# Recurrent layer: the low half of the state formed column by column, the whole state written once at the end of the step

## The chip, the cores and the metric

The program runs on one core of a Trainium2 chip. The metric is the device time of one execution in microseconds (us), the median over the runs of a kernel. Five engines work side by side: PE (TensorE, the matmuls; its weight loads are shown apart as PEld), DVE (VectorE), ACT (ScalarE), POOL (GpSimd) and SP (SyncE, DMA issue). They order each other by semaphores alone.

## The reference, cut to what matters

The program is a two-layer graph network over 1250 nodes with 512 features. The piece that the change touches is the feed-forward stage of the first layer, an LSTM that walks the 1250 nodes one after the other with a batch of one:

```python
combined = jnp.concatenate((x_t, h_prev), axis=1)
f_t = jax.nn.sigmoid(combined @ W_f + b_f)
i_t = jax.nn.sigmoid(combined @ W_i + b_i)
c_tilde = jnp.tanh(combined @ W_c + b_c)
c_t = f_t * c_prev + i_t * c_tilde
o_t = jax.nn.sigmoid(combined @ W_o + b_o)
h_t = o_t * jnp.tanh(c_t)
```

`x_t @ W` is known ahead for all nodes. `h_prev @ W` is a product of one vector of 512 with a matrix of 512 by 2048, and each step needs the result of the one before.

## The kernel before, in words

`rows_and_lstm` runs the recurrence, while in the first part of it the same engines also prepare the rows of later nodes, 256 at a time (`CHUNKS` is 5), between the steps. Each engine has its own program, and the order in it is the order in which the code calls the helpers. Nothing reorders it at run time.

The state `h` lies with 128 features to a column, in four columns (512 features). In the tile `hp` every column is held as two half-precision numbers, a high part at place 30 and a low part at place 31, whose sum is the state to about single precision. `par` is the parity of the step: two copies of `hp` are used in turn. Columns 0 and 1 are half q = 0 of the state, columns 2 and 3 half q = 1.

PE, `step` at L1624: `rows(par, q, k)` at L1607 multiplies column k of the state into half q of the gates, 16 matmuls in groups of four. `hp` is the operand that LDWEIGHTS loads, and the weights `w16` stream past it. PE waits for `s_h[0]` (columns 0 and 1 ready), runs three calls of `rows` (48 matmuls) that need only these columns, waits for `s_h[1]` (columns 2 and 3), and runs the other five (80 matmuls). Then come 12 matmuls into `l_spare` that nobody reads (L1621, 4 of them in a step that is busy with rows).

DVE, `step` at L1899, in its order: transpose gates of half 0 out of PSUM (`to_columns`, L1860), add them up (`add_up`, L1866), transpose half 1, form the terms of the new cell for half 0 (`cell_terms`, L1872), the output gate of half 0 (`open_gate`, L1877), add up half 1, the new cell of half 0 (`cell_sum`, L1883), the terms of half 1, then

```python
high(t, par, 0)
cell_sum(t, 1)
low(t, par, 0)
open_gate(t, 1)
high(t, par, 1)
low(t, par, 1)
```

`high` (L1886) waits for the tanh of the cell (`s_tcell`) and for the output gate (`s_open`). It issues two products `go * tc`: one written in half precision as the high part in `hp` (L1890), and one in single precision into `full` (L1891), which signals `s_full[q]`. `low` (L1893) waits for `s_full[q]`, subtracts the high part from `full` (L1896) and signals `s_h[q]`, for which PE waits.

ACT, `step` at L1733: tanh of the gates of both halves (L1736), tanh of the cells of both halves (L1741), the input terms of the next step laid out (L1724), and, after `s_full[1]`, the whole state copied from `full` into the output tile (L1746).

Of the kernel before, what the change touches and what calls it, by code (L numbers as in the profile page):

```python
# [11 lines left out]
ALU = mybir.AluOpType  # L12
# [5 lines left out]
N = 1250  # L18
# [1381 lines left out]
def on_act(i):  # L1400
    return (i < WO or i - LNF in (2, 3, 11, 12) or i - LNL in (2, 3)
            or (FF1 <= i < FF2 or i >= XIN) and i % 2 == 1)
# [21 lines left out]
def rows_and_lstm(g, d, x, h, acc, wo_w2, w1, columns, late, spare_rows, spare_column, scale, h_scale):  # L1424
# [7 lines left out]
    with ExitStack() as s0:  # L1432
        def sb(name, shape, dt=F32):
            return s0.enter_context(nc.sbuf_tensor(name, shape, dt))

        def sem(name):
            return s0.enter_context(g.semaphore(f"l_{name}"))
# [4 lines left out]
        hp = sb("l_hp", [P, 2, KC, 2 * SPREAD], F16)  # L1442
        z = sb("l_z", [P, 2, 8])
        th = sb("l_th", [P, KC, GATES + 1])
        terms = sb("l_terms", [P, KC, 2])
        go = sb("l_go", [P, KC])
        tc = sb("l_tc", [P, KC])
        full = sb("l_full", [P, 2, KC])
# [26 lines left out]
        def pair(name):  # L1475
            return [sem(f"{name}{q}") for q in range(2)]

        s_gates, s_turned, s_sum, s_tanh, s_terms, s_open, s_cell, s_tcell, s_full, s_h = [
            pair(n) for n in ("gates", "turned", "sum", "tanh", "terms", "open", "cell", "tcell", "full", "h")]
        s_kept, s_input, s_clean = sem("kept"), sem("input"), sem("clean")  # L1480
        row_pe, row_act, row_dve = sem("row_pe"), sem("row_act"), sem("row_dve")
        s_divided, s_high, s_packed, s_scaled, wx_in, w2_in = (sem("divided"), sem("high"), sem("packed"),
                                                        sem("scaled"), sem("wx_in"), sem("w2_in"))
# [12 lines left out]
        def packing(k, gate_n):  # L1496

            v = wh[:, k, :, :].rearrange("p a n -> p (a n)").rearrange(
                "p (a q r) -> p a q r", q=GATES, r=32)[:, :, gate_n, :]
            o = w16[:, :, k, :, :].rearrange("p a j (b q r) -> p a (j b) q r", q=GATES, r=32)[:, :, :, gate_n, :]  # L1500
            return v, o, scale[:, 0:1] if gate_n < 3 else scale[:, 1:2]
# [23 lines left out]
        def _(pe):  # L1525
# [81 lines left out]
            def rows(par, q, k, first=False, signal=None):  # L1607
                for half in range(2):
                    for v in range(2):
                        for j in range(4):  # L1610
                            mm = pe.matmul(banks[par][q][32 * j:32 * j + 32, 0:128],  # L1611
                                           hp[:, par, k, 30 - 30 * v:62 - 30 * v],
                                           w16[:, half, k, j, 256 * q + 128 * v:256 * q + 128 * v + 128],
                                           start=first and half == 0 and v == 0,
                                           stop=k == KC - 1 and half == 1 and v == 1)
                if signal is not None:
                    mm.then_inc(signal, 1)

            def unread(k):
                for j in range(4):  # L1620
                    pe.matmul(spare[32 * j:32 * j + 2, 0:512], w16[:, 0, k, j, 0:2], w16[:, 0, k, j, :],  # L1621
                              start=True, stop=True)

            def step(t, par, busy=False):  # L1624
                pe.wait_ge(s_h[0], t + 1)
                rows(par, 0, 0, first=True)
                rows(par, 0, 1)
                rows(par, 1, 0, first=True)
                pe.wait_ge(s_h[1], t + 1)
                rows(par, 0, 2)  # L1630
                rows(par, 0, 3, signal=s_gates[0])
                rows(par, 1, 1)
                rows(par, 1, 2)
                rows(par, 1, 3, signal=s_gates[1])
                unread(0)
                if not busy:
                    unread(1)
                    unread(2)
# [46 lines left out]
        def _(act):  # L1685
# [37 lines left out]
            def lay_input(row, par):  # L1723
                act.activation(turn[:, par, :, :, 0:34:33].rearrange("p q g v -> p q v g"),  # L1724
                               row.rearrange("p (g q v) a -> p (a q) v g", g=GATES, q=2),
                               ACT.Copy).then_inc(s_input, 1)
# [6 lines left out]
            def step(t, par, row, c=0, i=None):  # L1733
                for q in range(2):
                    act.wait_ge(s_sum[q], t + 1)
                    act.activation(th[:, 2 * q:2 * q + 2, 1:],  # L1736
                                   z[:, q, :].rearrange("p (j m) -> p j m", m=GATES), ACT.Tanh,
                                   scale=2.0 ** -Z_BITS).then_inc(s_tanh[q], 1)
                for q in range(2):
                    act.wait_ge(s_cell[q], t + 1)  # L1740
                    act.activation(tc[:, 2 * q:2 * q + 2], th[:, 2 * q:2 * q + 2, 0], ACT.Tanh,  # L1741
                                   scale=0.5).then_inc(s_tcell[q], 1)
                lay_input(row, 1 - par)
                act.wait_ge(s_full[1], t + 1)
                column = slice(t, t + 1) if isinstance(t, int) else bass.ds(t, 1)
                act.activation(h[:, :, column].rearrange("p j a -> p (j a)"), full[:, par, :],  # L1746
                               ACT.Copy).then_inc(s_kept, 1)
                if i is not None and on_act(i):
                    rows_step(c, i)

            act.preload_act_table(ACT.Tanh)
            for i in range(STEPS):
                if on_act(i):
                    rows_step(0, i)
                if WO <= i < WO + M16:
                    v, o, s = packing(*divmod(i - WO, GATES))
# [24 lines left out]
        def _(dve):  # L1781
# [74 lines left out]
            def to_columns(t, par, q):  # L1856
                dve.wait_ge(s_gates[q], t + 1)
                if q == 0:
                    dve.wait_ge(s_input, t + 1)
                dve.transpose(turn[:, par, q, :, 1:33],  # L1860
                              banks[par][q][:, 0:128].rearrange("p (m r) -> p m r", r=32)).then_inc(s_turned[q], 1)

            def add_up(t, par, q):
                dve.wait_ge(s_turned[q], t + 1)
                three = turn[:, par, q, :, :].rearrange("p g (v e) -> p v g e", e=SPREAD)[:, :, :, 0:3]
                dve.tensor_reduce(z[:, q, :].rearrange("p (v g) -> p v g", g=GATES), three, AX.X,  # L1866
                                  ALU.add).then_inc(s_sum[q], 1)

            def cell_terms(t, q):
                two = slice(2 * q, 2 * q + 2)  # L1870
                dve.wait_ge(s_tanh[q], t + 1)
                dve.scalar_tensor_tensor(terms[:, two, :], th[:, two, 1:3], 1.0, th[:, two, 0:GATES + 1:GATES],  # L1872
                                         ALU.add, ALU.mult).then_inc(s_terms[q], 1)
# [12 lines left out]
            def high(t, par, q):  # L1886
                two = slice(2 * q, 2 * q + 2)
                dve.wait_ge(s_tcell[q], t + 1)
                dve.wait_ge(s_open[q], t + 1)
                dve.tensor_tensor(hp[:, 1 - par, two, 30], go[:, two], tc[:, two], ALU.mult)  # L1890
                dve.tensor_tensor(full[:, par, two], go[:, two], tc[:, two], ALU.mult).then_inc(s_full[q], 1)  # L1891

            def low(t, par, q):  # L1893
                two = slice(2 * q, 2 * q + 2)
                dve.wait_ge(s_full[q], t + 1)
                dve.tensor_tensor(hp[:, 1 - par, two, 31], full[:, par, two], hp[:, 1 - par, two, 30],  # L1896
                                  ALU.subtract).then_inc(s_h[q], 1)

            def step(t, par, c=0, i=None):  # L1899
                to_columns(t, par, 0)  # L1900
                add_up(t, par, 0)
                to_columns(t, par, 1)
                cell_terms(t, 0)
                open_gate(t, 0)
                add_up(t, par, 1)
                cell_sum(t, 0)
                cell_terms(t, 1)
                high(t, par, 0)
                cell_sum(t, 1)
                low(t, par, 0)  # L1910
                open_gate(t, 1)
                high(t, par, 1)
                low(t, par, 1)
                if i is not None and on_dve(i):
                    rows_step(c, i)

# [9 lines left out]
            for i in range(STEPS):  # L1926
                if on_dve(i):
                    rows_step(0, i)
                if WO <= i < WO + M16:
                    v, o, s = packing(*divmod(i - WO, GATES))  # L1930
# [9 lines left out]
            g.link(dve, dve.memset(th[:, :, :], 0.0))  # L1940
            dve.memset(turn[:, :, :, :, :], 0.0).then_inc(s_clean, 1)
            g.link(dve, dve.memset(hp[:, 1, :, :], 0.0))
            dve.memset(hp[:, 0, 0:2, :], 0.0).then_inc(s_h[0], 1)
            dve.memset(hp[:, 0, 2:4, :], 0.0).then_inc(s_h[1], 1)
            for c in range(1, CHUNKS):
                a = (c - 1) * W
                for t in range(a - 2 if a else 0, a):
# [8 lines left out]
            with dve.Fori(a + W, N, 2) as t:  # L1956
                step(t, 0)
                step(t + 1, 1)
            dve.wait_ge(s_h[1], N + 1)
            dve.wait_ge(s_kept, N)  # L1960
            dve.scalar_tensor_tensor(x[:, :, 0:N], h[:, :, 0:N], h_scale[:, 1:2], x[:, :, 0:N], ALU.mult, ALU.add)

# [520 lines left out]
```

## Time and profile before

| what | value |
|---|---|
| runs of the kernel | 6790.67 us median of three (6790.51 to 6796.21) |
| profiled execution | 6798.07 us |
| its span, first to last instruction | 6796.3 us |
| busy share PE, PEld, DVE, ACT, POOL | 79%, 54%, 57%, 28%, 10% |
| mean granted TensorE clock | 0.959 |
| the recurrence (L1611, first to last start) | 1332.7 to 5699.2 us |

The profiled execution is 7.4 us longer than the median run. A row of a group has the line, the engine, the operation, the tiles (out <- in) with their shapes and the count, then after the first bar the busy time in us and the mean duration of one in ns, then after the second bar the engine's idle time just before these instructions in us and what ended it. A row of the timeline has the start in us from the start of the span, the duration in us, and the same names. Durations of instructions that follow each other on one engine may overlap.

### The profile page before, as it was taken

To read this page: it belongs to the slowest core of one execution; us is meant where nothing else is said; L and a number is where in the kernel's file an instruction comes from. 1 tells how busy PE (TensorE), PEld (TensorE's weight loads), DVE (VectorE), ACT (ScalarE), POOL (GpSimd) and SP (SyncE) were. 2 spreads that over 40 slices of the span, in tenths; PEclk is the share of its full clock that TensorE was granted. 3 is DMA by queue.
4 is the path that set the end of the run, shared out by engine and by line. 5 is a ranking of instruction groups with operands and counts; after the bars stand their busy time and mean duration, and the time that the engine had idled before them with its cause. 6 is when DMAs were issued, how large, how long until landed. Compare 5 with 4: busy or idle time off the path is not lost. (4 is left out here: it accounts for less than half of the span.)

```text
span 6796.3 us, 407849 instructions
## 1 busy us (share of the span) xinstructions
PE 5343.8 (79%) x179409; PEld 3649.1 (54%) x179409; DVE 3855.9 (57%) x22435; ACT 1916.3 (28%) x8979; POOL 676.5 (10%) x716
## 2 busy tenths in 40 slices
PE   1688947788777888777887778877777777977798
PEld 1343424566555666555665566655555555543445
DVE  6408856466666666666666666666666665662112
ACT  1111058433333333333333333333333332101011
POOL 0635435000000000000000000000000000530000
PEclk7899979999999999999999999999999999997799
DMA  2225455200000000000000000000000001220100
GB/s 76 87 56 148 128 146 155 70 27 29 3 0 0 18 29 14 0 0 9 27 25 0 0 7 28 25 0 0 0 0 0 0 0 42 82 56 25 50 0 16
DMA packets 165412, 234.35 MB, mean 34 GB/s; under 512 B 89741, under 2 KB 128269, under 8 KB 161050
## 3 DMA queue, kind: packets, MB, share of 16 engines
q0 software_dynamic: 41952, 116.33, 6.2%
q1 hardware_dynamic: 123066, 112.80, 5.3%
q8 instruction: 243, 3.98, 0.2%
q14 instruction: 151, 1.24, 0.1%
HBM read 216.51 MB, written 12.55 MB: 34 GB/s over the span
## 5 line engine op out<-in xcount | busy, mean ns | idle before, releaser
L1611 PE MATMUL l_bank<-l_w,l_hp 128*32 128x128 f16 x160000 | 2497.5, 220 | 832.0 <-DVE l_hp L1896 784.1
L1611 PEld LDWEIGHTS l_bank<-l_w,l_hp 128*32 128x32 f16 x160000 | 2258.1, 97 | 1446.6 <-DVE l_hp L1896 1372.5
L1860 DVE STREAM_TRANSPOSE agg<-l_bank 128x128 f32<-128x128 f32 x2500 | 792.5, 317 | 1213.8 <-PE l_bank L1611 1045.9
L1736 ACT ACTIVATE l_th<-l_z 128x8 f32<-128x8 f32 x2500 | 523.7, 209 | 2191.1 <-DVE l_z L1866 2191.1
L1621 PE MATMUL l_spare<-l_w 128*2 128x512 f16 x12312 | 889.0, 379 | 18.1 <-issue 18.1
L2081 POOL DMA_INDIRECT ga_rows<-r_table,dst_t x176 | 166.8, 948 | 4672.0 <-DMA r_table<-c_r 4546.2
L1741 ACT ACTIVATE l_tc<-l_th 128x2 f32<-128x2 f32 x2500 | 490.7, 196 | 466.3 <-DVE l_th L1883 466.3
L1872 DVE SCALAR_TENSOR_TENSOR l_terms<-l_th 128x4 f32<-128x4 f32 x2500 | 357.4, 143 | 256.5 <-ACT l_th L1736 256.5
L1890 DVE TENSOR_TENSOR l_hp<-l_go,l_tc 128x2 f16<-128x2 f32 x2500 | 421.9, 169 | 132.2 <-ACT l_tc L1741 1.4
L1866 DVE TENSOR_REDUCE l_z<-agg 128x8 f32<-128x24 f32 x2500 | 447.3, 179 | 42.6
L1896 DVE TENSOR_TENSOR l_hp<-l_full,l_hp 128x2 f16<-128x2 f32 x2500 | 422.3, 169 | 44.1 <-DVE l_full L1891 0.6
L1891 DVE TENSOR_TENSOR l_full<-l_go,l_tc 128x2 f32<-128x2 f32 x2500 | 386.1, 154 | 1.3 <-issue 1.3
L1883 DVE SCALAR_TENSOR_TENSOR l_th<-l_terms 128x2 f32<-128x2 f32 x2500 | 385.0, 154 | 1.1 <-issue 1.1
L1877 DVE SCALAR_TENSOR_TENSOR l_go<-l_th,l_half_h 128x2 f32<-128x2 f32 x2500 | 379.8, 152 | 0.1
L1746 ACT ACTIVATE xn<-l_full 128x4 f32 (+1 forms) x1250 | 261.6, 209 | 313.9 <-DVE l_full L1891 313.8
L1621 PEld LDWEIGHTS l_spare<-l_w 128*2 128x2 f16 x12312 | 260.4, 84 | 131.3 <-issue 22.7
L1289 PE MATMUL at_bank<-at_rows,at_onehot 128*128 128x512 f32 x352 | 211.0, 684 | 104.8 <-DVE at_rows L1262 62.8
L1724 ACT ACTIVATE agg<-l_xp 128x16 f32 (+1 forms) x1251 | 279.0, 223 | 0.2 <-issue 0.2
L2396 DVE TENSOR_TENSOR e_masked<-e_h,e_m_all 128x512 f32<-128x512 f32 (+1 forms) x72 | 40.0, 597 | 321.8 <-PE e_h L2352 321.8
L2367 PE MATMUL e_y<-e_hid,e_w 128*128 128x512 f32 (+1 forms) x576 | 220.7, 538 | 0.0
L1554 PE MATMUL l_row_bank<-l_xp,w 128*128 128x256 f32 x704 | 197.7, 407 | 19.6 <-ACT l_xp L1703 10.3
L931 PE MATMUL sm_q_bank<-q_sb,sm_spread 128*128 x352 | 183.6, 631 | 21.6 <-DVE sm_k_rows L1035 18.9
(432 smaller groups left out, 5127.1 us busy)
## 6 DMA issues: line engine op xcount, KB each, us to landing
w<-in_g_W SPq DMA_DIRECT2D x128, 128.0 KB, 2.1
w<-in_l_Wx SPq DMA_DIRECT2D x128, 128.0 KB, 2.1
keys<-in_src_by_tile SPq DMA_DIRECT2D x7, 1344.0 KB, 6.7
e_w<-in_e_W SPq DMA_DIRECT2D x2, 4096.0 KB
wh<-in_l_Wh SPq DMA_DIRECT2D x1, 4096.0 KB, 17.7
late<-in_l_Wh SPq DMA_DIRECT2D x1, 4096.0 KB, 19.0
late<-in_l_Wx SPq DMA_DIRECT2D x1, 4096.0 KB, 12.9
w<-in_g_Wo SPq DMA_DIRECT2D x32, 128.0 KB, 2.3
```

The lines of the kernel that those rows point to most:

```text
L1611: mm = pe.matmul(banks[par][q][32 * j:32 * j + 32, 0:128], hp[:, par, k, 30 - 30 * v:62 - 30 * v], w16[:, half, k, j, 256 * q + 128 * v:25 ...
L1621: pe.matmul(spare[32 * j:32 * j + 2, 0:512], w16[:, 0, k, j, 0:2], w16[:, 0, k, j, :], start=True, stop=True)
L1736: act.activation(th[:, 2 * q:2 * q + 2, 1:], z[:, q, :].rearrange("p (j m) -> p j m", m=GATES), ACT.Tanh, scale=2.0 ** -Z_BITS).then_inc(s ...
L1741: act.activation(tc[:, 2 * q:2 * q + 2], th[:, 2 * q:2 * q + 2, 0], ACT.Tanh, scale=0.5).then_inc(s_tcell[q], 1)
L1860: dve.transpose(turn[:, par, q, :, 1:33], banks[par][q][:, 0:128].rearrange("p (m r) -> p m r", r=32)).then_inc(s_turned[q], 1)
L1866: dve.tensor_reduce(z[:, q, :].rearrange("p (v g) -> p v g", g=GATES), three, AX.X, ALU.add).then_inc(s_sum[q], 1)
L1872: dve.scalar_tensor_tensor(terms[:, two, :], th[:, two, 1:3], 1.0, th[:, two, 0:GATES + 1:GATES], ALU.add, ALU.mult).then_inc(s_terms[q], 1)
L1877: dve.scalar_tensor_tensor(go[:, two], th[:, two, 3], 1.0, half_h[:, :], ALU.add, ALU.mult).then_inc(s_open[q], 1)
L1883: dve.scalar_tensor_tensor(th[:, two, 0], terms[:, two, 0], 0.5, terms[:, two, 1], ALU.mult, ALU.add).then_inc(s_cell[q], 1)
L1890: dve.tensor_tensor(hp[:, 1 - par, two, 30], go[:, two], tc[:, two], ALU.mult)
L1891: dve.tensor_tensor(full[:, par, two], go[:, two], tc[:, two], ALU.mult).then_inc(s_full[q], 1)
L1896: dve.tensor_tensor(hp[:, 1 - par, two, 31], full[:, par, two], hp[:, 1 - par, two, 30], ALU.subtract).then_inc(s_h[q], 1)
```

## The change

`low` no longer reads `full`. It is called for one column at a time and computes `tc * go - high`, with `scalar_tensor_tensor`: `tc` is the tensor, the column of `go` is its scalar operand (one number to a partition, read from memory), and the high part is the second tensor. It waits for a new semaphore `s_half[q]`, which the high part signals. `high` issues one instruction instead of two. The single-precision product for the output moves to a new function `keep`, one instruction of four columns at the end of the step, with one semaphore `s_full` instead of two. `s_h[q]` now counts columns, two to a step, and PE waits once more: for the first column ahead of the first 16 matmuls and for the second ahead of the next 32.

```diff
             def step(t, par, busy=False):
-                pe.wait_ge(s_h[0], t + 1)
+                pe.wait_ge(s_h[0], t * 2 + 1)
                 rows(par, 0, 0, first=True)
+                pe.wait_ge(s_h[0], t * 2 + 2)
                 rows(par, 0, 1)
                 rows(par, 1, 0, first=True)
-                pe.wait_ge(s_h[1], t + 1)
+                pe.wait_ge(s_h[1], t * 2 + 2)
...
-                act.wait_ge(s_full[1], t + 1)
+                act.wait_ge(s_full, t + 1)
...
                 dve.wait_ge(s_tcell[q], t + 1)
                 dve.wait_ge(s_open[q], t + 1)
-                dve.tensor_tensor(hp[:, 1 - par, two, 30], go[:, two], tc[:, two], ALU.mult)
-                dve.tensor_tensor(full[:, par, two], go[:, two], tc[:, two], ALU.mult).then_inc(s_full[q], 1)
-
-            def low(t, par, q):
-                two = slice(2 * q, 2 * q + 2)
-                dve.wait_ge(s_full[q], t + 1)
-                dve.tensor_tensor(hp[:, 1 - par, two, 31], full[:, par, two], hp[:, 1 - par, two, 30],
-                                  ALU.subtract).then_inc(s_h[q], 1)
+                dve.tensor_tensor(hp[:, 1 - par, two, 30], go[:, two], tc[:, two], ALU.mult).then_inc(s_half[q], 1)
+
+            def low(t, par, q, v):
+                one = slice(2 * q + v, 2 * q + v + 1)
+                dve.wait_ge(s_half[q], t + 1)
+                dve.scalar_tensor_tensor(hp[:, 1 - par, one, 31], tc[:, one], go[:, one], hp[:, 1 - par, one, 30],
+                                         ALU.mult, ALU.subtract).then_inc(s_h[q], 1)
+
+            def keep(t, par):
+                dve.tensor_tensor(full[:, par, :], go[:, :], tc[:, :], ALU.mult).then_inc(s_full, 1)
...
                 high(t, par, 0)
                 cell_sum(t, 1)
-                low(t, par, 0)
+                low(t, par, 0, 0)
+                low(t, par, 0, 1)
                 open_gate(t, 1)
                 high(t, par, 1)
-                low(t, par, 1)
+                low(t, par, 1, 0)
+                low(t, par, 1, 1)
+                keep(t, par)
```

The rest of the diff adapts the clearing of `hp` ahead of the first step and the last wait to the new counts.

How the end of a step stands on DVE before, from the terms of half 1 on (L1872 is `cell_terms`, L1890 and L1891 are `high`, L1883 `cell_sum`, L1896 `low`, L1877 `open_gate`, L1860 the first transpose of the next step):

```order
L1872 SCALAR_TENSOR_TENSOR l_terms<-l_th 128x4
L1890 TENSOR_TENSOR l_hp<-l_go,l_tc 128x2
L1891 TENSOR_TENSOR l_full<-l_go,l_tc 128x2
L1883 SCALAR_TENSOR_TENSOR l_th<-l_terms 128x2
L1896 TENSOR_TENSOR l_hp<-l_full,l_hp 128x2
L1877 SCALAR_TENSOR_TENSOR l_go<-l_th,l_half_h 128x2
L1890 TENSOR_TENSOR l_hp<-l_go,l_tc 128x2
L1891 TENSOR_TENSOR l_full<-l_go,l_tc 128x2
L1896 TENSOR_TENSOR l_hp<-l_full,l_hp 128x2
```

The same place in the changed program, where `high` is L1891, `low` L1896, `keep` L1900, and the lines of the other helpers are one higher than before:

```order
L1873 SCALAR_TENSOR_TENSOR l_terms<-l_th 128x4
L1891 TENSOR_TENSOR l_hp<-l_go,l_tc 128x2
L1884 SCALAR_TENSOR_TENSOR l_th<-l_terms 128x2
L1896 SCALAR_TENSOR_TENSOR l_hp<-l_tc,l_go,l_hp 128x1 x2
L1878 SCALAR_TENSOR_TENSOR l_go<-l_th,l_half_h 128x2
L1891 TENSOR_TENSOR l_hp<-l_go,l_tc 128x2
L1896 SCALAR_TENSOR_TENSOR l_hp<-l_tc,l_go,l_hp 128x1 x2
L1900 TENSOR_TENSOR l_full<-l_go,l_tc 128x4
```

Between `high` of half 0 and `high` of half 1 there stood four instructions (the write of `full`, `cell_sum`, `low`, `open_gate`). Now there stand four as well, two of them the one-column `low`; behind `high` of half 1 there stood two and now stand three.

On PE a step before, with the waits (the names in brackets are old names of semaphores that are used again here: st_z_done is `s_h[0]`, st_summed is `s_h[1]`):

```order
L1611 MATMUL l_bank<-l_w,l_hp 32x128 [waits st_z_done]
L1611 MATMUL l_bank<-l_w,l_hp 32x128 x47
L1611 MATMUL l_bank<-l_w,l_hp 32x128 [waits st_summed]
L1611 MATMUL l_bank<-l_w,l_hp 32x128 x79
L1621 MATMUL l_spare<-l_w 2x512 x12
```

The same step in the changed program:

```order
L1611 MATMUL l_bank<-l_w,l_hp 32x128 [waits st_z_done]
L1611 MATMUL l_bank<-l_w,l_hp 32x128 x15
L1611 MATMUL l_bank<-l_w,l_hp 32x128 [waits st_z_done]
L1611 MATMUL l_bank<-l_w,l_hp 32x128 x31
L1611 MATMUL l_bank<-l_w,l_hp 32x128 [waits st_summed]
L1611 MATMUL l_bank<-l_w,l_hp 32x128 x79
```

The matmuls and their order are the same. A second wait for half 0 stands ahead of the 17th, and the wait for half 1 still stands ahead of the 49th.

## Rows read from the trace of the kernel before

**Rows 1.** Busy time by engine in the recurrence; the last four columns are clock and DMA.

```profile
1332.00:5700.00 4368.00, 3508.79 (x173624) 2670.37 (x173624) 2700.34 (x20215) 1397.08 (x7673) 0.00 (x0) 1.00 0.03 9
```

**Rows 2.** The group of the recurrent matmuls, and their idle time by releaser (us, times).

```profile
L1611 PE MATMUL l_bank<-l_w,l_hp 128*32 128x128 f16 x160000 | 2497.5, 220 | 832.0 <-DVE l_hp L1896 784.1
...
  issue: 115.3, 213
```

**Rows 3.** Timeline of one undisturbed step, from the second transpose on.

```profile
5003.28 0.21 ACT L1736 ACTIVATE l_th<-l_z 128x8 f32<-128x8 f32 x1 [1.25 <-DVE l_z L1866]
...
5003.39 0.32 DVE L1860 STREAM_TRANSPOSE agg<-l_bank 128x128 f32<-128x128 f32 x1
...
5004.07 0.19 ACT L1741 ACTIVATE l_tc<-l_th 128x2 f32<-128x2 f32 x1
5004.19 0.17 DVE L1872 SCALAR_TENSOR_TENSOR l_terms<-l_th 128x4 f32<-128x4 f32 x1 [0.20 <-ACT l_th L1736]
5004.29 0.17 DVE L1890 TENSOR_TENSOR l_hp<-l_go,l_tc 128x2 f16<-128x2 f32 x1
5004.36 0.15 DVE L1891 TENSOR_TENSOR l_full<-l_go,l_tc 128x2 f32<-128x2 f32 x1
5004.44 0.15 DVE L1883 SCALAR_TENSOR_TENSOR l_th<-l_terms 128x2 f32<-128x2 f32 x1
5004.55 0.17 DVE L1896 TENSOR_TENSOR l_hp<-l_full,l_hp 128x2 f16<-128x2 f32 x1
5004.62 0.20 ACT L1741 ACTIVATE l_tc<-l_th 128x2 f32<-128x2 f32 x1 [0.37 <-DVE l_th L1883]
5004.63 0.15 DVE L1877 SCALAR_TENSOR_TENSOR l_go<-l_th,l_half_h 128x2 f32<-128x2 f32 x1
...
5004.77 0.79 PEld L1611 LDWEIGHTS l_bank<-l_w,l_hp 128*32 128x32 f16 x56 [1.30 <-DVE l_hp L1896]
5004.78 0.91 PE L1611 MATMUL l_bank<-l_w,l_hp 128*32 128x128 f16 x52 [0.80 <-DVE l_hp L1896]
5004.89 0.17 DVE L1890 TENSOR_TENSOR l_hp<-l_go,l_tc 128x2 f16<-128x2 f32 x1
...
5005.16 0.17 DVE L1896 TENSOR_TENSOR l_hp<-l_full,l_hp 128x2 f16<-128x2 f32 x1
```

**Rows 4.** Weight loads started in windows from 5004.77 to 5004.945, 5005.395 and 5005.41.

```profile
5004.77 0.23 PEld L1611 LDWEIGHTS l_bank<-l_w,l_hp 128*32 128x32 f16 x16 [1.30 <-DVE l_hp L1896]
...
5004.77 0.68 PEld L1611 LDWEIGHTS l_bank<-l_w,l_hp 128*32 128x32 f16 x48 [1.30 <-DVE l_hp L1896]
...
5004.77 0.73 PEld L1611 LDWEIGHTS l_bank<-l_w,l_hp 128*32 128x32 f16 x50 [1.30 <-DVE l_hp L1896]
```

**Rows 5.** DVE groups: two of the step, and two with 512 elements.

```profile
L1890 DVE TENSOR_TENSOR l_hp<-l_go,l_tc 128x2 f16<-128x2 f32 x2500 | 421.9, 169 | 132.2 <-ACT l_tc L1741 1.4 <-issue 0.6
L1891 DVE TENSOR_TENSOR l_full<-l_go,l_tc 128x2 f32<-128x2 f32 x2500 | 386.1, 154 | 1.3 <-issue 1.3
...
L1932 DVE SCALAR_TENSOR_TENSOR l_w<-late,l_scale,l_w 128x512 f16<-128x512 f32 x16 | 11.6, 746 | 3.5 <-ACT l_w L1757 3.5
...
L2208 DVE SCALAR_TENSOR_TENSOR a_k<-a_k,ga_k_low 128x512 f32<-128x512 f32 x10 | 6.8, 682 | 0.0
```

**Rows 6.** Timelines of DVE where one instruction follows another at once.

```profile
1241.49 1.41 DVE L1932 SCALAR_TENSOR_TENSOR l_w<-late,l_scale,l_w 128x512 f16<-128x512 f32 x2
1242.81 0.69 DVE L1798 TENSOR_TENSOR l_xp<-edge,l_stat 128x512 f32<-128x512 f32 x1
...
1263.33 0.43 DVE L1831 SCALAR_TENSOR_TENSOR l_xp<-edge,l_xp 128x256 f32<-128x256 f32 x1 [6.21 <-ACT l_xp L1715]
1263.68 0.42 DVE L1835 TENSOR_TENSOR x<-x,edge 128x256 f32<-128x256 f32 x1
...
1279.22 0.48 DVE L1844 SCALAR_TENSOR_TENSOR x<-l_row_bank,columns,x 128x256 f32<-128x256 f32 x1 [1.24 <-PE l_row_bank L1554]
1279.62 0.68 DVE L1851 TENSOR_TENSOR agg<-agg,pos_i 128x512 f32<-128x512 f32 x1
```

More of the change, by code:

```diff
@@ L1476, in pair @@
             return [sem(f"{name}{q}") for q in range(2)]
-        s_gates, s_turned, s_sum, s_tanh, s_terms, s_open, s_cell, s_tcell, s_full, s_h = [
-            pair(n) for n in ("gates", "turned", "sum", "tanh", "terms", "open", "cell", "tcell", "full", "h")]
-        s_kept, s_input, s_clean = sem("kept"), sem("input"), sem("clean")
+        s_gates, s_turned, s_sum, s_tanh, s_terms, s_open, s_cell, s_tcell, s_half, s_h = [
+            pair(n) for n in ("gates", "turned", "sum", "tanh", "terms", "open", "cell", "tcell", "half", "h")]
+        s_full, s_kept, s_input, s_clean = sem("full"), sem("kept"), sem("input"), sem("clean")
         row_pe, row_act, row_dve = sem("row_pe"), sem("row_act"), sem("row_dve")
@@ L1942, in _ @@
             g.link(dve, dve.memset(hp[:, 1, :, :], 0.0))
-            dve.memset(hp[:, 0, 0:2, :], 0.0).then_inc(s_h[0], 1)
-            dve.memset(hp[:, 0, 2:4, :], 0.0).then_inc(s_h[1], 1)
+            for q in range(2):
+                for j in (2 * q, 2 * q + 1):
+                    dve.memset(hp[:, 0, j, :], 0.0).then_inc(s_h[q], 1)
             for c in range(1, CHUNKS):
@@ L1958, in _ @@
                 step(t + 1, 1)
-            dve.wait_ge(s_h[1], N + 1)
+            dve.wait_ge(s_h[1], 2 * N + 2)
             dve.wait_ge(s_kept, N)
```

## The prediction, as put on record before the result

> **What bounds the kernel now.** I read the table of busy time first. The recurrence fills 4368 us, with PE busy for 3509, DVE for 2700, and a granted TensorE clock of 1.00, which is the 2.4 GHz level [rows 1]. No engine is full, so a chain through several engines sets the time. The groups say which: PE stood idle for 784 us ahead of the recurrent matmuls, waiting for `low` (L1896) [rows 2]. So the last wait of a step is PE's wait for the state. The timeline of one step gives the chain that closes the loop: second transpose at 5003.39, tanh of cell half 0 at 5004.07, `high` of half 0 at 5004.29, the write of `full` at 5004.36, `low` of half 0 at 5004.55, first weight load at 5004.77 [rows 3]. All 1250 steps have it (2500 of L1890, two to a step [rows 5]). A change of 0.01 us in this chain is 12.5 us of time.
>
> There is a second chain beside it. PE works through 48 matmuls on half 0 before it needs half 1. The 49th weight load starts at 5005.40: 48 have started by 5005.395 and 50 by 5005.41 [rows 4]. `low` of half 1 starts at 5005.16 and ends at 5005.33 [rows 3]. From `low` to PE it takes 0.05 us (5004.55 + 0.169 = 4.72, load at 4.77 [rows 3, 5]), so half 1 is ready at 5005.38. **The second chain has 0.02 us to spare.** That is the reading on which the forecast rests.
>
> **Durations I use.** Times below count from the start of `high` of half 0 (5004.29 = 0).
>
> - From the end of a DVE instruction to one that waits for its result: `full` starts at 0.07 and `low` at 0.26, 0.19 later, of which 0.154 is the operation [rows 3, 5]. That leaves 0.036.
> - From `open_gate` of half 1 to `high` of half 1: 5004.63 to 5004.89, 0.26 start to start [rows 3]. The tanh that `high` also waits for ends at 5004.82, 0.07 ahead, whereas for half 0 it ended at 5004.26 and `high` followed 0.03 later. So `open_gate` is what half 1 waits for, and its place in DVE's order counts.
> - A small DVE instruction occupies DVE for 0.07 to 0.08 until the next may start (5004.29, 5004.36, 5004.44 [rows 3]), though it lasts 0.154 to 0.169.
> - The new operation, one column with a scalar operand from memory, doesn't occur in the recurrence. Its nearest row is L1932: the same operation with such an operand and half-precision output, 746 ns for 512 elements. L2208 has the same number without that operand and in single precision: 682. Half precision accounts for 169 - 154 = 15 [rows 5], so the operand costs about 0.05 us. It also holds the engine: two of L1932 take 1241.49 to 1242.81, 0.66 each. L1831, 256 elements without the operand, hands on after 0.35, and 256 more elements add 0.682 - 0.43 = 0.25, so 0.60 without it. L1844, 256 elements with it, lasts 0.48 and hands on after 0.40, against 0.43 and 0.35 [rows 6]. All say 0.05, and the resolution allows 0.04 to 0.06. I take 0.05: the new `low` lasts 0.217 and holds DVE for 0.13. The bound below is no cost at all, as a one-column operation might show.
>
> **The change part by part.**
>
> *Half 0.* Removed: the write of `full` and the wait for it. `low` of column 0 waits for `high` itself: 0.169 + 0.036 = 0.205, where it stood at 0.26. `cell_sum` between them is not in the way: its terms are ready at 5004.19 + 0.165 + 0.036 = 0.10, and with 0.07 of DVE time it is past at 0.17. But the new `low` lasts 0.217 and ends at 0.42; the old one ended at 0.43. PE's first load moves from 0.48 to 0.47. **The gain at the head of the step is 0.01 us.** Column 1 follows at 0.335, ends at 0.55, is seen at 0.60; PE needs it for the 17th load, at 0.47 + 0.18 = 0.65 (16 have started by 5004.945 [rows 4]). The added wait on PE is covered, and a covered wait is free: the one ahead of the 49th load is such a wait now.
>
> *Half 1.* `open_gate` of half 1 comes behind two instructions that each hold DVE for 0.13: 0.205 + 0.26 = 0.465, where it stood at 0.34. `high` of half 1 moves to 0.725 (was 0.60). The two `low` start at 0.725 + 0.205 = 0.93 and 1.06; the last ends at 1.28 (was 1.04), and the 49th weight load can start at 1.33. PE would reach it at 0.47 + 0.63 = 1.10. **So PE stops in the middle of its matmuls, for 0.23 us.** About 0.04 comes back: at the head of a step the first matmul follows its load by 0.01 [rows 3], while in the stream a load runs a group of four ahead of its matmuls, 0.63/12 = 0.05, and this lead is not needed after a stop. I take 0.19, and 0.23 as the other end.
>
> *Sum.* 0.19 - 0.01, with the rounding of the readings 0.17 us to a step, times 1250 = 212 us. Everything behind the 49th matmul (the gates, both transposes, the tanh) moves by that amount.
>
> Against it: PE also idles for reasons of instruction issue, 213 times for 115 us [rows 2]. Where that falls into the first 48 of 128 matmuls, the new wait hides in it: 213 x 48/128 = 80 steps, 14 us.
>
> *`keep` and the output copy.* `keep` holds DVE behind the last `low`, from 1.19 to 1.34. The next transposes come over 0.5 us later, and the chain waits for neither it nor the ACT copy: ACT idles for 1.25 us ahead of the next tanh [rows 3]. Cost: nothing in a plain step. If that cover is gone, as in a few dozen steps with long row work on DVE or ACT behind it, at most 0.3 us each; I put 3 us. Memory traffic and the number of matmuls don't change.
>
> **212 - 14 + 3 = 201 us more.** Against the profiled execution (6798.07) this is 6999; the median run is 7.4 below the profiled one, which makes 6992. I round to 6990.
>
> The Trainium skill (Perfetto Trace Analysis, section Optimizing Scalar/DVE Operations) says that where the vector engine is not saturated but causes bubbles elsewhere, breaking up instructions may let work finish sooner. By that rule alone PE could start on the first column earlier, and the time would fall by the 38 us of the first rival below. The rows here speak against it: the split leaves the fixed part of each operation (0.169 us for two columns) and adds an operand of 0.05 [rows 5, 6].
>
> **The rivals.**
>
> 1. *Faster: the operand costs nothing for one column.* Then `low` lasts 0.168 and holds DVE for 0.07: column 0 ends at 0.375, first load 0.425 (0.055 earlier), `open_gate` at 0.36, `high` of half 1 at 0.62, last `low` from 0.90 to 1.07, ready at 1.12 against 1.055 for the 49th load; with the 0.04 back PE stops for 0.025. Net 0.03 less, 38 us: 6753. The price enters four times (three times as time that DVE is held or as duration behind half 1, once at the head), so the net is four times the price less 0.03, and it turns at a price of 0.01. For it: no row has so small an operation. Against it: the price is the same at 256 and 512 elements, so it is no matter of size [rows 5, 6].
> 2. *No change: the operand lengthens the operation but doesn't hold DVE.* Then the head gains 0.01, the last `low` starts at 0.90 and ends at 1.12, ready at 1.17 against 1.10; less 0.04 that is 0.03, net 0.01 to 0.02: some 15 us, about 6805. Against it: the hand-over of 0.40 against 0.35, and 0.66 against 0.60 [rows 6].
> 3. *Slower still: nothing comes back after the stop, and the operand costs 0.06.* Net 0.17 + 0.04 + 0.04 = 0.25, 312 us, less the same 11: 7092.
>
> That the edit would not do what it says is excluded by the order of instructions.
>
> **How the numbers follow.** The forecast with its own bounds (price 0.04 to 0.06, 0.13 to 0.21 net, and 0.04 more without the return) covers 6940 to 7090 and gets 0.77. Rival 1 gets 0.08, rival 2 gets 0.07, a price between those of the forecast and of rival 2 gets 0.05 (6800 to 6940), rival 3 and beyond 0.03. To hold eight in ten I go a little below the forecast's own low end: 6920 to 7090. A measurement of this kernel can tell 0.2% (14 us) from no change. Faster by more has rival 1: 0.08. Within it lies most of rival 2: 0.06. Slower has the rest: 0.86.
>
> **What the profile after would show.** The one-column `low`: near 215 ns, and 0.13 from one to the next. `high` of half 1 near 0.72 after `high` of half 0. A gap in the weight loads ahead of the 49th in every step, ended by the `low` of half 1, near 0.2; the idle time of PE ahead of L1611 grows by that. The first load at 0.47. I am wrong if the loads run on without a gap, if the new `low` lasts 170 ns, or if a gap opens ahead of the 17th load.

## The result, and the profile after

The changed kernel takes 7001.36 us (median), the one before 6791.44 in the same comparison: a ratio of 1.0308, with a 95% interval of 1.0296 to 1.0319. The forecast was 6990 with a range of 6920 to 7090. The profiled execution of the changed kernel has a span of 7001.2 us, 204.9 more than the one before.

The recurrent matmuls run from 1332.8 to 5901.5 us, 4568.7 against 4366.5 before, so 202 of the 205 us lie in the recurrence. These are the timeline rows of one plain step of the changed kernel (start, duration, engine, line; `high` is L1891, `cell_sum` L1884, `low` L1896, `open_gate` L1878, `keep` L1900), and the first row of the next step:

```profile
5101.21 0.17 DVE L1891 TENSOR_TENSOR l_hp<-l_go,l_tc 128x2 f16<-128x2 f32 x1
5101.31 0.16 DVE L1884 SCALAR_TENSOR_TENSOR l_th<-l_terms 128x2 f32<-128x2 f32 x1
5101.41 0.35 DVE L1896 SCALAR_TENSOR_TENSOR l_hp<-l_tc,l_go,l_hp 128x1 f16<-128x1 f32 x2
...
5101.68 0.15 DVE L1878 SCALAR_TENSOR_TENSOR l_go<-l_th,l_half_h 128x2 f32<-128x2 f32 x1
5101.68 0.68 PEld L1611 LDWEIGHTS l_bank<-l_w,l_hp 128*32 128x32 f16 x48 [1.29 <-DVE l_hp L1896]
5101.69 2.16 PE L1611 MATMUL l_bank<-l_w,l_hp 128*32 128x128 f16 x128 [0.78 <-DVE l_hp L1896]
5101.93 0.17 DVE L1891 TENSOR_TENSOR l_hp<-l_go,l_tc 128x2 f16<-128x2 f32 x1
5102.14 0.35 DVE L1896 SCALAR_TENSOR_TENSOR l_hp<-l_tc,l_go,l_hp 128x1 f16<-128x1 f32 x2
5102.41 0.15 DVE L1900 TENSOR_TENSOR l_full<-l_go,l_tc 128x4 f32<-128x4 f32 x1
5102.54 1.13 PEld L1611 LDWEIGHTS l_bank<-l_w,l_hp 128*32 128x32 f16 x80 [0.18 <-DVE l_hp L1896]
...
5104.80 0.17 DVE L1891 TENSOR_TENSOR l_hp<-l_go,l_tc 128x2 f16<-128x2 f32 x1
```

The weight loads are what to look at. Before, all of a step ran in one piece [rows 3, 4]. Now they come as 48 and 80, with an idle stretch of 0.18 us between them that `low` ends. From the start of `high` of half 0, the first load comes at 0.47 (0.48 before), `open_gate` of half 1 at 0.47 (0.34), `high` of half 1 at 0.72 (0.60), the 49th load at 1.33 (1.11). The step is 3.59 us long. Before it was 3.41, from this row of its timeline to the 5004.29 of [rows 3]:

```profile
5000.88 0.17 DVE L1890 TENSOR_TENSOR l_hp<-l_go,l_tc 128x2 f16<-128x2 f32 x1
```

The groups of the changed kernel that answer to [rows 2, 5] (busy us, mean ns, then idle us and its releaser), and ahead of them the weight loads of the kernel before:

```profile
L1611 PEld LDWEIGHTS l_bank<-l_w,l_hp 128*32 128x32 f16 x160000 | 2258.1, 97 | 1446.6 <-DVE l_hp L1896 1372.5 <-issue 71.1
```

```profile
L1611 PE MATMUL l_bank<-l_w,l_hp 128*32 128x128 f16 x160000 | 2710.0, 220 | 820.9 <-DVE l_hp L1896 772.9
L1611 PEld LDWEIGHTS l_bank<-l_w,l_hp 128*32 128x32 f16 x160000 | 2269.4, 97 | 1637.0 <-DVE l_hp L1896 1575.7
...
L1896 DVE SCALAR_TENSOR_TENSOR l_hp<-l_tc,l_go,l_hp 128x1 f16<-128x1 f32 x5000 | 882.6, 219 | 44.8 <-issue 0.5
```

PE's idle time ahead of these matmuls did not grow: it fell from 784 to 773 us. Its busy time grew, by 212 us, with the same matmuls at the same mean of 220 ns. The stop lies within what the profile counts as busy, because the ends of matmuls are modelled and a matmul of 0.22 that is still under way covers a gap of 0.18. It shows in the weight loads, not in the matmuls: their idle time until `low` grew from 1372.5 to 1575.7 us, by 203, as much as the recurrence. The granted clock over the recurrence is 1.00 (2.4 GHz) in both kernels: [rows 1], and after

```profile
1332.00:5902.00 4570.00, 3722.52 (x173621) 2682.36 (x173624) 3093.73 (x21460) 1398.14 (x7673) 0.00 (x0) 1.00 0.03 9
```

### The profile page after: what moved, and what is told of

Same layout as the page of the kernel before. It is cut to its first block and busy times, and to the rows that moved or that the text cites. A ratio compares the mean times of both kernels' runs of the same rounds, so it can differ in the third digit from the quotient of the medians.

```text
span 7001.2 us, 410223 instructions
## 1 busy us (share of the span) xinstructions
PE 5560.8 (79%) x179409; PEld 3660.9 (52%) x179409; DVE 4250.4 (61%) x23687; ACT 1916.9 (27%) x8979; POOL 677.8 (10%) x716
## 5 line engine op out<-in xcount | busy, mean ns | idle before, releaser
L1611 PE MATMUL l_bank<-l_w,l_hp 128*32 128x128 f16 x160000 | 2710.0, 220 | 820.9 <-DVE l_hp L1896 772.9
L1611 PEld LDWEIGHTS l_bank<-l_w,l_hp 128*32 128x32 f16 x160000 | 2269.4, 97 | 1637.0 <-DVE l_hp L1896 1575.7
L1896 DVE SCALAR_TENSOR_TENSOR l_hp<-l_tc,l_go,l_hp 128x1 f16<-128x1 f32 x5000 | 882.6, 219 | 44.8 <-issue 0.5
L1891 DVE TENSOR_TENSOR l_hp<-l_go,l_tc 128x2 f16<-128x2 f32 x2500 | 421.6, 169 | 133.3 <-issue 2.2
L1884 DVE SCALAR_TENSOR_TENSOR l_th<-l_terms 128x2 f32<-128x2 f32 x2500 | 394.1, 158 | 0.6 <-issue 0.6
L1878 DVE SCALAR_TENSOR_TENSOR l_go<-l_th,l_half_h 128x2 f32<-128x2 f32 x2500 | 380.4, 152 | 0.0
L1900 DVE TENSOR_TENSOR l_full<-l_go,l_tc 128x4 f32<-128x4 f32 x1250 | 194.4, 156 | 0.0
```

Source lines behind the costliest of these rows:

```text
L1611: mm = pe.matmul(banks[par][q][32 * j:32 * j + 32, 0:128], hp[:, par, k, 30 - 30 * v:62 - 30 * v], w16[:, half, k, j, 256 * q + 128 * v:25 ...
L1878: dve.scalar_tensor_tensor(go[:, two], th[:, two, 3], 1.0, half_h[:, :], ALU.add, ALU.mult).then_inc(s_open[q], 1)
L1884: dve.scalar_tensor_tensor(th[:, two, 0], terms[:, two, 0], 0.5, terms[:, two, 1], ALU.mult, ALU.add).then_inc(s_cell[q], 1)
L1896: dve.scalar_tensor_tensor(hp[:, 1 - par, one, 31], tc[:, one], go[:, one], hp[:, 1 - par, one, 30], ALU.mult, ALU.subtract).then_inc(s_h[ ...
```

## The experiments

Theory: the operand from memory makes each `low` about 0.05 us longer and holds DVE as much longer; that puts `open_gate`, `high` and both `low` of half 1 late, and PE stops ahead of its 49th load. Rivals: the number of instructions, the second wait of PE, or `keep`.

**The operand taken away** (in all four `low`, on the changed kernel):

```diff
-                dve.scalar_tensor_tensor(hp[:, 1 - par, one, 31], tc[:, one], go[:, one], hp[:, 1 - par, one, 30],
+                dve.scalar_tensor_tensor(hp[:, 1 - par, one, 31], tc[:, one], 1.0, hp[:, 1 - par, one, 30],
```

> The four one-column `low` of the changed kernel with the constant 1.0 in place of the column of `go`: the same operation, size, places and waits, only the operand from memory is gone. The low half is then tc - high, so the product with the gate is left out of it. Theory (the operand makes each `low` 0.05 us longer and holds DVE as much longer): the one-column `low` lasts near 170 ns and hands on after 0.08, the first load comes 0.06 earlier than in the kernel before, PE stops for 0.02 to 0.03 ahead of the 49th load, in all 0.03 to 0.04 us a step less than before: 6740 to 6755 us. Rival (it is the number of instructions, the added wait on PE, or `keep` that costs): these are all still here, so the time stays near 7000.

Measured: 6727.74 us, ratio to the kernel before 0.9907 (0.9890 to 0.9923). Its timeline:

```profile
5000.67 0.17 DVE L1891 TENSOR_TENSOR l_hp<-l_go,l_tc 128x2 f16<-128x2 f32 x1
...
5000.87 0.23 DVE L1896 SCALAR_TENSOR_TENSOR l_hp<-l_tc,l_hp 128x1 f16<-128x1 f32 x2
...
5001.02 0.15 DVE L1878 SCALAR_TENSOR_TENSOR l_go<-l_th,l_half_h 128x2 f32<-128x2 f32 x1
...
5001.09 1.80 PEld L1611 LDWEIGHTS l_bank<-l_w,l_hp 128*32 128x32 f16 x128 [1.23 <-DVE l_hp L1896]
```

and its group:

```profile
L1896 DVE SCALAR_TENSOR_TENSOR l_hp<-l_tc,l_hp 128x1 f16<-128x1 f32 x5000 | 580.6, 159 | 43.7 <-DVE l_hp L1891 0.4 <-issue 0.2
```

One constant in place of one operand takes 274 us away. The operation falls from 219 to 159 ns, two of them with what follows from 0.27 to 0.15, and the loads take 1.80 again from first to last. Everything that the rivals blame (instructions, waits, `keep`) is still here, and the kernel is faster than the one before. The operand is the cause. The gain is larger than expected by 12 to 27 us. With one column and no operand the operation takes 159 ns, not the 168 I had put. By the medians over the steps of the two traces the first load comes 0.07 earlier than in the kernel before, not 0.06. Half 1 is still late: the 49th load comes 0.678 after the first, 0.05 more than the 0.628 before, but 0.04 of that comes back, so that 0.01 is left of the 0.02 to 0.03 that had been put.

**`open_gate` moved.** On the changed kernel, ahead of both `low` of half 0, or between them:

```diff
+                open_gate(t, 1)
                 low(t, par, 0, 0)
                 low(t, par, 0, 1)
-                open_gate(t, 1)
```

```diff
                 low(t, par, 0, 0)
-                low(t, par, 0, 1)
                 open_gate(t, 1)
+                low(t, par, 0, 1)
```

> The changed kernel with `open_gate` of half 1 moved from behind the two `low` of half 0 to ahead of them, right behind `cell_sum`. Theory (most of the stop of PE comes because `open_gate`, and behind it `high` of half 1, stand behind two instructions that hold DVE for 0.13 each): `high` of half 1 is then bound by its tanh, near 0.57 after `high` of half 0 instead of 0.72; the first `low` starts 0.01 to 0.02 later; the stop ahead of the 49th load shrinks from 0.18 to about 0.02; 0.02 us a step over the kernel before, near 6815 us. Rival (the two `low` of half 1 themselves are what makes half 1 late): the stop keeps at least half its size, 6890 or more.

> The changed kernel with `open_gate` of half 1 between the two `low` of half 0. Theory: it stands 0.13 earlier than in the changed kernel, so `high` of half 1 moves from 0.72 to 0.59 and the last `low` ends 0.13 earlier; the stop ahead of the 49th load shrinks from 0.18 to 0.05; the second column of half 0 comes 0.07 later and is still in time for the 17th load; net 0.04 us a step over the kernel before, near 6840 us. Rival (the two `low` of half 1 are the cause): 6900 or more; rival (the 17th load has no room): a gap opens ahead of the 17th load.

Measured: 6830.48 us with it first (ratio to the kernel before 1.0061, 1.0044 to 1.0077) and 6858.00 with it between (1.0103, 1.0086 to 1.0119). Timeline with it first:

```profile
5002.33 0.17 DVE L1891 TENSOR_TENSOR l_hp<-l_go,l_tc 128x2 f16<-128x2 f32 x1
5002.44 0.16 DVE L1884 SCALAR_TENSOR_TENSOR l_th<-l_terms 128x2 f32<-128x2 f32 x1
5002.51 0.15 DVE L1878 SCALAR_TENSOR_TENSOR l_go<-l_th,l_half_h 128x2 f32<-128x2 f32 x1
5002.59 0.34 DVE L1896 SCALAR_TENSOR_TENSOR l_hp<-l_tc,l_go,l_hp 128x1 f16<-128x1 f32 x2
...
5002.85 1.01 PEld L1611 LDWEIGHTS l_bank<-l_w,l_hp 128*32 128x32 f16 x72 [1.33 <-DVE l_hp L1896]
...
5002.87 0.17 DVE L1891 TENSOR_TENSOR l_hp<-l_go,l_tc 128x2 f16<-128x2 f32 x1
5003.07 0.35 DVE L1896 SCALAR_TENSOR_TENSOR l_hp<-l_tc,l_go,l_hp 128x1 f16<-128x1 f32 x2
```

Here the loads run past the 49th (72 in one piece up to the window's end), so the stop is gone although half 1 still has its two `low` with operands. What is left is at the head: `low` of column 0 starts at 0.26, and the first load at 0.52 against 0.48 before. 0.03 to 0.04 times 1250 is 38 to 50 us, and 40.5 were measured. I had expected 25, since I had put `cell_sum` at its earliest start and not counted that three instructions at 0.07 to 0.11 apart now stand ahead of `low`.

Timeline with it between:

```profile
5001.45 0.17 DVE L1891 TENSOR_TENSOR l_hp<-l_go,l_tc 128x2 f16<-128x2 f32 x1
...
5001.93 1.86 PEld L1611 LDWEIGHTS l_bank<-l_w,l_hp 128*32 128x32 f16 x128 [1.29 <-DVE l_hp L1896]
...
5002.05 0.17 DVE L1891 TENSOR_TENSOR l_hp<-l_go,l_tc 128x2 f16<-128x2 f32 x1
5002.26 0.35 DVE L1896 SCALAR_TENSOR_TENSOR l_hp<-l_tc,l_go,l_hp 128x1 f16<-128x1 f32 x2
```

`high` of half 1 is at 0.60, as before the change. The last `low` ends at 5002.61, seen 0.05 later at 5002.66; PE needs it at 5001.93 + 0.63 = 5002.56, so it is 0.10 late, of which 0.04 comes back. With 0.01 gained at the head this is 0.05 a step, 62 us; 68 were measured, where 0.04 a step had been put. The second column of half 0 is a little late here: the 17th load comes 0.064 after the 16th, where it was 0.046 (medians over the steps), a small gap that one of the rivals had named. It adds nothing, since PE waits longer for half 1. So the place of `open_gate` carries most of the loss (7001 to 6858), and the two `low` of half 1 the rest of the stop.

**The split without the operand** (on the kernel before; the subtraction from `full` one column at a time, PE's waits as in the change):

```diff
-                dve.wait_ge(s_full[q], t + 1)
-                dve.tensor_tensor(hp[:, 1 - par, two, 31], full[:, par, two], hp[:, 1 - par, two, 30],
-                                  ALU.subtract).then_inc(s_h[q], 1)
+                for v in range(2):
+                    one = slice(2 * q + v, 2 * q + v + 1)
+                    dve.wait_ge(s_full[q], t + 1)
+                    dve.tensor_tensor(hp[:, 1 - par, one, 31], full[:, par, one], hp[:, 1 - par, one, 30],
+                                      ALU.subtract).then_inc(s_h[q], 1)
```

> The kernel before with `low` cut into one column each, still from `full` by a subtraction without an operand from memory, and with the waits of PE as in the changed kernel (a second one ahead of the 17th load). It has two instructions more on DVE than before, one more than the change, and neither `keep` nor the operand. Theory: each added instruction costs its 0.07 to 0.08 of DVE: `open_gate` 0.08 later, the last `low` 0.16 later, PE stops for about 0.09 ahead of the 49th load, the first load stays where it is: near 6900 us. Rival (the price is one of the operand alone, a further instruction is free): near 6791. Rival (the split and its waits cost all): 7000.

Measured: 6869.44 us, ratio 1.0116 (1.0099 to 1.0133). Its timeline:

```profile
5002.18 0.17 DVE L1891 TENSOR_TENSOR l_hp<-l_go,l_tc 128x2 f16<-128x2 f32 x1
...
5002.66 1.20 PEld L1611 LDWEIGHTS l_bank<-l_w,l_hp 128*32 128x32 f16 x80 [1.29 <-DVE l_hp L1898]
...
5002.85 0.17 DVE L1891 TENSOR_TENSOR l_hp<-l_go,l_tc 128x2 f16<-128x2 f32 x1
...
5003.12 0.23 DVE L1898 TENSOR_TENSOR l_hp<-l_full,l_hp 128x1 f16<-128x1 f32 x2
```

`high` of half 1 is at 0.67. The last `low` ends at 5003.35, is seen at 5003.40, and is needed at 5002.66 + 0.63 = 5003.29: 0.11 late, 0.07 after what comes back, 86 us of which 79 were measured. So a plain instruction on this chain isn't free either, and splitting by itself gains nothing at the head: the first load stays at 0.48. The expected 6900 was too much by 31, because I had put the one-column operation at the length of the two-column one and its hand-over at 0.08.

**`keep` alone** (on the kernel before, into a tile of its own):

```diff
                 low(t, par, 1)
+                keep(t, par)
```

> The kernel before with `keep` added alone: the whole state formed once more at the end of the step, into a tile of its own, and ACT's copy waiting for that. One more DVE instruction in a step, none taken away. Theory (`keep` and the later ACT copy lie beside PE's matmuls): no change, 6791 within 0.2%. Rival (`keep`, or ACT's later copy, is part of the loss): 0.08 us a step, 6890.

Measured: 6799.48 us, ratio 1.0014 (1.0005 to 1.0023). No 0.08 a step, but not quite nothing: 9 us in all, where 3 had been put. Which steps pay it is not shown; a plain step is as long as before (median 3.41 us in both traces).

**Half 0 by the change, half 1 as before** (on the changed kernel):

```diff
                 low(t, par, 0, 0)
-                low(t, par, 0, 1)
                 open_gate(t, 1)
+                low(t, par, 0, 1)
                 high(t, par, 1)
-                low(t, par, 1, 0)
-                low(t, par, 1, 1)
+                low_of_full(t, par)
                 keep(t, par)
```

(The clearing of `hp` and the waits for half 1 and for `full`, which follow from this, are left out here.) `low_of_full` writes two columns of `full` and subtracts, as `high` and `low` did before, and `keep` writes the other two.

> Half 0 as in the changed kernel (one column at a time with the operand, two waits of PE), with `open_gate` of half 1 between its two `low`; half 1 as in the kernel before (`full`, then one `low` of two columns); `keep` writes the two columns of half 0. Theory: the first load keeps its gain of 0.01 us, `high` of half 1 stands where it stood before, PE never stops: 0.01 us a step less than before, 6775 to 6780, so just at what can be measured. Rival (the second wait of PE or the split of half 0 costs something by itself): slower than before, 6800 or more.

Measured: 6782.68 us, ratio 0.9993 (0.9984 to 1.0002): no difference that the interval can tell. The loads run in one piece and the first comes at 0.48:

```profile
4999.96 0.17 DVE L1892 TENSOR_TENSOR l_hp<-l_go,l_tc 128x2 f16<-128x2 f32 x1
...
5000.44 1.80 PEld L1611 LDWEIGHTS l_bank<-l_w,l_hp 128*32 128x32 f16 x128 [1.29 <-DVE l_hp L1899]
...
5000.56 0.17 DVE L1892 TENSOR_TENSOR l_hp<-l_go,l_tc 128x2 f16<-128x2 f32 x1
```

So PE's second wait costs nothing that can be seen. The 17th load comes 0.02 late here too, and the 49th still comes 0.628 after the first, as before the change (medians over the steps). The same medians have the first load 0.01 earlier than in the kernel before (0.478 against 0.488). That is 12 us, and `keep` cost 9 when alone; the 8 us between the medians of the runs lie in that range, and the interval of the ratio includes no gain at all.

**Three factors without the operand.** `low` needs `tc * go - high`, three tensors. A scan carries a running value v along the free dimension; over three elements to a column it forms 0 * v + 1, then tc * 1 - 0, then go * tc - high, and so both columns of a half in one instruction. `tg` holds 0, tc and go side by side, and the constants lie beside the state in a wider `hp` (the lines for the layout and for PE's waits are left out here):

```diff
-            def low(t, par, q, v):
-                one = slice(2 * q + v, 2 * q + v + 1)
+            def low(t, par, q):
+                two = slice(2 * q, 2 * q + 2)
                 dve.wait_ge(s_half[q], t + 1)
-                dve.scalar_tensor_tensor(hp[:, 1 - par, one, 31], tc[:, one], go[:, one], hp[:, 1 - par, one, 30],
-                                         ALU.mult, ALU.subtract).then_inc(s_h[q], 1)
+                both = hp[:, 1 - par, two, :].rearrange("p j e -> p (j e)")
+                dve.tensor_tensor_scan(both[:, 1::32], tg[:, two, :].rearrange("p j a -> p (j a)"), both[:, 0::32], 0.0,
+                                       ALU.mult, ALU.subtract).then_inc(s_h[q], 1)
```

> Both columns of a half in one instruction without an operand from memory: `tensor_tensor_scan`, which carries a running value along the free dimension, over six elements, three to a column: 0 times the value, plus 1; times tc; times go, minus the high part. The constants and the values between lie beside the state in `hp`, which is wider for it and lies in a free part of another tile; PE's waits are those of the kernel before; `full` is written by `keep` alone. Theory (what costs in the change is the operand and the second instruction, and what the wait for `high` in place of `full` gains is 0.06 us): `low` starts at 0.205 after `high`. A scan of 10 elements took 179 ns and one of 176 elements 525 in the kernel before, so this one near 171 plus 15 for half precision: it ends at 0.39 where the old one ended at 0.43. The first load comes 0.045 earlier, `high` of half 1 near 0.56, no stop of PE: 6730 to 6740 us, faster than both kernels. Rival (a scan of few elements lasts 0.24 or more, or holds DVE for 0.17 or more): no faster than before.

Measured: 6740.37 us, ratio to the kernel before 0.9922 (0.9909 to 0.9936). It beats both kernels. Timeline:

```profile
5002.41 0.17 DVE L1891 TENSOR_TENSOR w<-l_tg 128x2 f16<-128x2 f32 x1
5002.51 0.16 DVE L1884 SCALAR_TENSOR_TENSOR l_th<-l_terms 128x2 f32<-128x2 f32 x1
5002.61 0.19 DVE L1897 TENSOR_TENSOR_SCAN w<-l_tg,w 128x6 f16<-128x6 f32 x1
5002.70 0.15 DVE L1878 SCALAR_TENSOR_TENSOR l_tg<-l_th,l_half_h 128x2 f32<-128x2 f32 x1
...
5002.85 0.73 PEld L1612 LDWEIGHTS l_bank<-l_w,w 128*32 128x32 f16 x52 [1.26 <-DVE w L1897]
...
5002.95 0.17 DVE L1891 TENSOR_TENSOR w<-l_tg 128x2 f16<-128x2 f32 x1
```

The scan lasts 0.19 and holds DVE for 0.09. The first load is at 0.44 against 0.48, `high` of half 1 at 0.54, and the loads pass the 49th without a stop. 0.04 times 1250 is 50 us, which is what was measured.

## Why the prediction was right, point by point

- **The bound.** The second chain with 0.02 us to spare was the right place. The 49th load came at 1.33, the value of the working, and the head gained the 0.01 that was put. No gap opened ahead of the 17th load: it comes 0.046 us after the 16th in both kernels.
- **The operand.** 0.05 us was put, from operations of 256 and 512 elements; it is 0.06 (219 against 159 ns). The length of the new operation, 0.217 in the forecast, was still right (0.219), because the one-column operation without the operand is 0.01 shorter than the two-column one. Two small errors cancelled.
- **What comes back after a stop.** 0.04 us was put, and it held in every kernel here in which half 1 was late. In the kernel before the 49th load comes 0.628 after the first and the first transpose 1.354 after it. This is how much later they came in the others (us, medians over the steps of each trace):

| kernel | 49th load later by | first transpose later by | came back |
|---|---|---|---|
| the change | 0.232 | 0.191 | 0.04 |
| `open_gate` between | 0.105 | 0.065 | 0.04 |
| the split from `full` | 0.113 | 0.073 | 0.04 |
| the operand taken away | 0.050 | 0.011 | 0.04 |

- **The sum was right in part by luck.** Its terms, 0.19 less 0.01, make 0.18 us a step; the forecast went on with 0.17. The median step grew by 0.181, so this alone was 12 us too little. On the other side, 0.181 times 1250 is 226 us, and the recurrence grew by 202: 24 us fell away where 14 had been put. The two misses nearly cancelled, and `keep`, put at 3 us, measured 9 when alone.
- **A misread row: the steps without a stop.** The 14 us came from 213 idle stretches of 115 us in all by instruction issue [rows 2]. That row adds matmuls and weight loads, so one pause can stand in it twice. PE's matmuls alone idled for 44.2 us in 85 stretches, the weight loads for 71.1 in 128. After the change the row reads

```profile
  issue: 91.1, 166
```

  of which 32.3 are the matmuls' and 58.7 the loads', about 12 us less on each side. What the pauses were said to do is still what happened. In the changed kernel 1189 steps have the stop and 61 don't, all of them among the first 1024, which have row work between the steps; in 46 of the 61 two of the first 48 loads start more than 0.15 us apart (0.05 at most is usual), a pause in which the wait can hide. 61 times 0.18 is 11 us of the 24. The rest lies in the first 1024 steps as well (the last 225 grew by 0.181 each) and isn't broken down further.
- **A step that failed:** I said that PE's idle time ahead of the matmuls would grow by the stop. It fell by 11 us, and the stop stands in PE's busy time and in the idle time of the weight loads.
- **The rule on breaking up.** The Trainium skill (Perfetto Trace Analysis, section Optimizing Scalar/DVE Operations) says that breaking up instructions may let work finish sooner. The runs put a condition to it. The split with the operand lost 210 us and the split from `full` lost 79; the split with a constant, where `low` waits for `high` alone, gained 62, and the scan gained 50 without a split. What gained was the shorter wait, not the pieces.

## What to carry to other kernels

Before a chain is shortened at its head, look at how much the chain beside it has to spare; here it was 0.02 us, and an instruction that holds an in-order engine 0.06 longer delays everything queued behind it. Count what stands ahead of an instruction in its engine's order, not only what it waits for: the place of one `open_gate` was worth 143 to 171 us. Where three tensors must meet in one small instruction, compare the operand from memory with other forms, as the scan here.

## What the runs showed of the hardware that was not expected

- The operand from memory costs about as much at one element (60 ns) as at 256 and 512 (0.05 us, [rows 5, 6]), in duration and in the time the engine is held (two `low` and the step to the next instruction: 0.27 us with it, 0.15 without).
- A scan of six elements on strided half-precision places takes 0.19 us and hands on after 0.09, little more than a product of two elements (0.17).
- A stop of 0.18 us in the middle of the matmuls is invisible in PE's idle time and shows only in its busy time and in the weight loads.
- After a late 49th load 0.04 us of the delay came back before the transpose, whether the load was 0.05 or 0.23 late.
